# Edge steps of a graph kernel worked on quad by quad, with two constant products on TensorE behind each quad

## The chip, the cores and the metric

The kernel runs on one core of one Trainium2 chip. The metric is the device time of one execution in microseconds; three runs gave a median of 3668.02 us. The core's engines work through queues of their own and meet at semaphores: TensorE (PE) multiplies, VectorE (DVE) and ScalarE (ACT) work elementwise, GpSimd (POOL) here issues indirect DMAs, SyncE (SP) issues plain ones.

## The reference

12500 nodes with 256 features each and 212500 weighted edges, sorted by their destination. The output is the input with two residual parts added:

```python
# x: 12500 x 256; src, dst, edge_weight: 212500 edges, dst sorted
msgs = layernorm(x)[src] * edge_weight[:, None]
agg = segment_sum(msgs, dst, num_segments=12500)
x = x + agg @ W.T + b
H = gelu(layernorm(x) @ W1 + b1)                 # 1024 hidden values
probs = softmax(H @ Wg + bg)                     # 8 experts
e = argmax(probs)                                # one expert for each node
x = x + probs[e] * (H @ Wd[e] + bd[e])
```

All of it is float32.

## The kernel before

The kernel has three phases. Up to about 105 us it normalises the nodes, writes the table `xn_table` to memory and works out index tables. From there to about 3060 us it works on the edges, interleaved with the hidden part of the feed-forward; this is the phase that the change touches. The rest routes the nodes to experts and multiplies by `Wd`.

In the edge phase the edges are taken 128 at a time (a tile), 16 tiles to a step, 104 steps. A step has four quads of four tiles. The nodes are taken in 25 groups of 512. A table worked out on the chip, `steps_i`, says what comes next: an edge step (kind 0, 1 or 2, the section of the ring it reads) or a node group (kind 3), which starts when all edges of its nodes are summed. TensorE, VectorE and the others each run a loop over that table and branch on the kind; nothing but semaphores ties them together.

An edge step goes through four hands:

- GpSimd (`gather_section`, L382) issues one indirect DMA per tile (L387): 128 rows of the node table by source index, 128 KB, into `xring` (shown as `big`), which holds three sections of 16 tiles. Ahead of every eighth tile it waits on `s_edge_mm`, which TensorE raises by four behind each quad: the tiles that lay there three steps ago must have been read.
- TensorE (`gather_step`, L489) waits for the whole section, `s_gath[h]`. `partial(q)` multiplies the four tiles of a quad by narrow one-hot weights `sel_narrow`, 32 columns each, into `psR` or `psG` by turns (L499). `place_quad(q)` multiplies VectorE's copy of that, `parts`, with a one-hot `place` of 64 columns into `psE` (L507), once `s_parts` says that the copy is there.
- VectorE (`gather_step`, L845) makes `place` (L864), copies each quad out (`copy_parts`, L853), prepares the next step's one-hot weights (L814, L824) in between, and adds what was placed to the sums (`accumulate`, L860), once `s_placed` says so.
- A step whose tiles span too many nodes takes another branch, `wide == 1`, which works on each tile by itself.

A node group (TensorE's `messages`, `hidden`, `transpose_xn2`) multiplies the sums by `W` (L535), and the normalised group before it by `W1` in eight chunks (L557), whose products ScalarE passes through gelu (L450, waiting on TensorE's `s_h`); then products with the gate weights and transposes of the hidden values follow. Its `hidden` waits for gelu of chunk c-2 ahead of chunk c.

What runs ahead is limited by the ring of three sections, by two buffers each of `psR`/`psG`, `parts` and `psE`, and by the fixed order in each engine's queue.

Of the kernel before, what the change touches and what calls it, by code (L numbers as in the profile page):

```python
# [38 lines left out]
STEP_TILES = 16  # L39
NG = -(-EDGES // (P * STEP_TILES))  # L40
SECTIONS = 3
QUAD = 4
QUADS = STEP_TILES // QUAD
# [20 lines left out]
ROUNDS = NT // RING2  # L64
BATCH = 10
PM0 = 2 * BATCH
IOTA = max(P, STEPS, NB, NT)
PAD_ROW = N + (-N) % 64

# [21 lines left out]
def build(nc, x, srcT, dstT, wT, gnn_WT, gnn_b, W1, b1T, Wg, bg, Wd, bd, out):  # L91
    assert PAD_ROW + P <= NODES and NB % LN_ROWS == 0
    ctx = ExitStack()
    with ctx:
# [6 lines left out]
        def sem(name):  # L101
            return ctx.enter_context(nc.semaphore(name))
# [120 lines left out]
        s_staged = sem("staged")  # L223
        s_pass = sem("pool_waits_passed")
        s_pass_dve = sem("dve_waits_passed")
        s_gath = [sem(f"gathered{h}") for h in range(SECTIONS)]
        s_sel = sem("sel_ready")
        s_edge_mm = sem("edge_matmul_done")
        s_narrow_eq = sem("narrow_onehots")
# [139 lines left out]
        def _(pool):  # L369
# [12 lines left out]
            def gather_section(g):  # L382
                h = g % SECTIONS
                for j in range(STEP_TILES):
                    if j % (STEP_TILES // 2) == 0:
                        pool.wait_ge(s_edge_mm, g * STEP_TILES + STEP_TILES // 2 + j)
                    nc.gpsimd.indirect_dma_start(  # L387
                        out=xring[:, h * STEP_TILES + j, :], out_offset=None, in_=xn_dram[:, :],
                        in_offset=bass.IndirectOffsetOnAxis(
                            ap=src_i[:, g * STEP_TILES + j:g * STEP_TILES + j + 1], axis=0)  # L390
                    ).then_inc(s_gath[h], 16)

            for g in range(NG):
                gather_section(g)
# [84 lines left out]
        def _(pe):  # L479
# [8 lines left out]
            pe.wait_ge(s_tabs, 1)  # L488
            def gather_step(g, h):  # L489

                pe.wait_ge(s_gath[h], (g + (SECTIONS - h)) * STEP_TILES * 16 // SECTIONS)
                wide, = load_columns(quads_i[0:1, bass.ds(g, 1), 0:1].rearrange("a b c -> a (b c)"), PE, 1)
                with pe.If(wide == 0):
                    def partial(q):

                        pe.wait_ge(s_narrow, g * 2 + q // 2 + 1)
                        for j in range(QUAD):
                            t = h * STEP_TILES + q * QUAD + j
                            mm = nc.tensor.matmul(psQ[q % 2][j * LANES:(j + 1) * LANES, 0:C], sel_narrow[:, t, :],  # L499
                                                  xring[:, t, :], start=True, stop=True)  # L500
                        mm.then_inc(s_edge_mm, QUAD)

                    def place_quad(q):

                        pe.wait_ge(s_parts, g * QUADS + q + 1)
                        for k in range(KC):
                            mm = nc.tensor.matmul(psE[q % 2][:, k * NARROW:(k + 1) * NARROW],  # L507
                                                  parts[:, q % 2, k * P:(k + 1) * P], place[:, q, :],
                                                  start=True, stop=True)
                        mm.then_inc(s_placed, 1)  # L510

                    partial(0)
                    for q in range(1, QUADS):
                        partial(q)
                        place_quad(q - 1)
                    place_quad(QUADS - 1)
                with pe.If(wide == 1):
                    for j in range(STEP_TILES):
                        n = g * STEP_TILES + j
                        pe.wait_ge(s_sel, n + 1)  # L520

                        pe.wait_ge(s_acc, n + ACC0 - 1)
                        for k in range(KC):
                            mm = nc.tensor.matmul(psE[j % 2][:, k * P:(k + 1) * P],
                                                  xring[:, h * STEP_TILES + j, k * P:(k + 1) * P],
                                                  sel[:, j % S_RING, :], start=True, stop=True)
                        mm.then_inc(s_edge_mm, 1)
                    pe.sem_inc(s_placed, QUADS)
# [127 lines left out]
        def _(dve):  # L656
# [155 lines left out]
            def narrow_onehots(g, start, half):  # L812
                n = STEP_TILES // 2
                nc.vector.tensor_tensor(  # L814
                    selv[:, bass.ds(start + half * n * LANES, n * LANES)].rearrange("p (t n) -> p t n", n=LANES),
                    iota[:, 0:LANES].unsqueeze(1).to_broadcast([P, n, LANES]),
                    rel_f[:, bass.ds(g * STEP_TILES + half * n, n)].unsqueeze(2).to_broadcast([P, n, LANES]),
                    ALU.is_equal).then_inc(s_narrow_eq, 1)
# [26 lines left out]
            def gather_step(g):  # L845
# [3 lines left out]
                with dve.If(wide == 0):  # L849
# [18 lines left out]

                    copy_parts(0)
                    narrow_onehots(g + 1, start, 0)  # L870
                    copy_parts(1)
                    narrow_weights(g + 1, start, 0)
                    accumulate(0)
                    copy_parts(2)
                    narrow_onehots(g + 1, start, 1)
                    accumulate(1)
                    copy_parts(3)
                    narrow_weights(g + 1, start, 1)
                    accumulate(2)
                    accumulate(3)  # L880
                    dve.sem_inc(s_sel, STEP_TILES)
                with dve.If(wide == 1):
# [260 lines left out]
```

## Time and profile before

| what | value |
| --- | --- |
| median of three runs | 3668.02 us (3662.88 to 3682.67) |
| profiled execution, own time | 3667.7 us |
| its span, first to last instruction | 3665.7 us |
| mean granted TensorE clock | 0.687 of full speed |
| TensorE busy with products | 2059.8 us, 56% |
| GpSimd busy | 1826.4 us, 50% |
| VectorE busy | 1152.4 us, 31% |
| ScalarE busy | 443.2 us, 12% |

The span leaves out 2.0 us at the ends. A float32 product shows as two records in the profile, so the eight records of one partial product of a quad are its four tiles.
### The profile page before, as it was taken

How to read it: one execution, taken by the hardware profiler on the slowest of the kernel's cores; microseconds unless marked ns; L12 is line 12 of the kernel's file. 1: busy time of each engine (PE TensorE's matmuls, PEld its weight loads, DVE VectorE, ACT ScalarE, POOL GpSimd, SP SyncE). 2: the span in 40 equal slices, each digit the busy share in tenths (PEclk: the TensorE clock that was granted, in tenths of full speed). 3: DMA queues.
4: the chain of work that ended last, by engine and by line, in shares of the span. 5: the costliest groups of instructions: out<-in, count | busy, mean ns of one | idle time of the engine just before them, and what ended most of it. 6: DMA issues, size and time to landing. Idle time of an engine off the chain costs nothing.

```text
span 3665.7 us, 40719 instructions
## 1 busy us (share of the span) xinstructions
PE 2059.8 (56%) x10526; PEld 1319.5 (36%) x10527; DVE 1152.4 (31%) x3507; ACT 443.2 (12%) x847; POOL 1826.4 (50%) x1988
## 2 busy tenths in 40 slices
PE   0134555355545555455545544555355548599998
PEld 0122333233322332233223322333233324588887
DVE  8121333233323332233223322332233324733332
ACT  5000000000000000000000000000000002044443
POOL 1656555644465445654554465445654440055554
PEclk9655666566656666566556656666566658799999
DMA  9323332333333332333233333333333231455554
GB/s 359 88 84 98 104 104 86 111 102 100 102 91 107 99 102 84 110 104 100 81 113 100 100 88 112 99 99 96 99 103 103 80 92 63 155 181 183 182 181 139
DMA packets 153598, 420.31 MB, mean 115 GB/s; under 512 B 33320, under 2 KB 67499, under 8 KB 150880
## 3 DMA queue, kind: packets, MB, share of 16 engines
q0 software_dynamic: 100032, 300.27, 27.9%
q1 hardware_dynamic: 53536, 119.73, 8.8%
q8 instruction: 7, 0.11, 0.0%
q14 instruction: 23, 0.19, 0.0%
HBM read 328.02 MB, written 92.82 MB: 115 GB/s over the span
## 4 chain that ended last, share of the span: by engine, by line
PE 37%; another core or an unknown queue 27%; issue 22%; DVE 7%; DVEq 5%; ACT 1%; DMA 0%; POOL 0%; ACTq 0%; POOLq 0%
PE psH L557 9%; PE psE L507 6%; PE psA L638 3%; PE psH L638 2%; PE psG L638 2%; PE psE L638 2%; PE psA L578 2%; PE psR L499 2%; PE psG L499 2%; DVEq L301 2%; PE psA L535 2%; DVE rows L942 1%; DVEq L295 1%; PE psG L564 1%
## 5 line engine op out<-in xcount | busy, mean ns | idle before, releaser
L387 POOL DMA_INDIRECT big<-xn_table,src_i x1664 | 1594.0, 958 | 1405.5 <-PE psG L499 601.5
L507 PE MATMUL psE<-place,parts 128*128 128x64 f32 x1664 | 444.2, 432 | 1008.4 <-DVE parts L853 805.4
L507 PEld LDWEIGHTS psE<-place,parts 128*128 128x128 f32 x1664 | 380.3, 324 | 1267.4 <-DVE parts L853 897.0
L557 PE MATMUL psH<-xn2T,w 128*128 128x512 f32 x800 | 436.6, 703 | 126.6 <-issue 67.7
L450 ACT ACTIVATE hidT<-psH,b 128x512 f32<-128x512 f32 x200 | 136.1, 687 | 2430.2 <-PE psH L557 899.5
L499 PE MATMUL psR<-big,sel_narrow 128*32 128x256 f32 x1664 | 215.4, 609 | 284.0 <-issue 284.0
L557 PEld LDWEIGHTS psH<-xn2T,w 128*128 128x128 f32 x800 | 175.9, 226 | 351.3 <-issue 275.6
L860 DVE TENSOR_TENSOR big<-psE,big 128x128 f32 x416 | 121.4, 292 | 539.1 <-remote 268.4
L853 DVE COPY parts<-psR 128x256 f32<-128x256 f32 x208 | 88.0, 423 | 518.5 <-remote 458.8
L499 PE MATMUL psG<-big,sel_narrow 128*32 128x256 f32 x1664 | 215.7, 609 | 0.0
L864 DVE TENSOR_TENSOR place<-iota,shift_f 128x256 f32<-128x256 f32 x104 | 44.4, 427 | 448.0 <-issue 448.0
L401 POOL COPY stage<-rel_f 128x1 int32 (+1 forms) x105 | 19.3, 184 | 292.6 <-DVEq L1064 186.2
L942 DVE COPY rows<-psA 128x512 f32<-128x512 f32 x200 | 128.9, 687 | 100.3 <-PE psA L578 96.3
L499 PEld LDWEIGHTS psR<-big,sel_narrow 128*32 128x32 f32 x1664 | 41.5, 137 | 317.9 <-issue 305.6
L853 DVE COPY parts<-psG 128x256 f32<-128x256 f32 x208 | 87.4, 420 | 199.7 <-remote 91.7
L404 POOL DMA_INDIRECT rows<-row_table,stage x105 | 104.4, 994 | 86.9 <-POOL stage L401 85.2
L578 PE MATMUL psA<-ident,hidT 128*128 128x128 f32 x800 | 121.3, 285 | 18.3 <-DVE rows L942 18.0
L412 POOL DMA_INDIRECT out<-big,st_out x105 | 107.5, 1023 | 43.6 <-issue 30.5
L578 PEld LDWEIGHTS psA<-ident,hidT 128*128 128x128 f32 x800 | 84.1, 140 | 70.6 <-DVE rows L942 49.3
L535 PE MATMUL psA<-wt,aggs 128*128 128x256 f32 x400 | 98.3, 402 | 4.7 <-issue 4.7
L638 PE MATMUL psA<-big,hidT 128*128 x432 | 99.3, 383 | 0.0
L535 PEld LDWEIGHTS psA<-wt,aggs 128*128 128x128 f32 x400 | 82.8, 207 | 32.4 <-issue 21.1
(194 smaller groups left out, 2195.2 us busy)
## 6 DMA issues: line engine op xcount, KB each, us to landing
row_table<-rows SPq DMA_DIRECT2D x25, 2064.0 KB
big<-xn_table,src_i POOLq DMA_INDIRECT x1664
big<-in_x SPq DMA_DIRECT2D x10, 1280.0 KB, 17.5
xn_table<-big SPq DMA_DIRECT2D x10, 1280.0 KB, 13.8
big<-in_x SPq DMA_DIRECT2D x25, 512.0 KB
row_table<-big SPq DMA_DIRECT2D x25, 512.0 KB, 3.0
big<-in_Wd SPq DMA_DIRECT2D x8, 1024.0 KB, 12.0
hidT<-in_dstT SPq DMA_DIRECT2D x2, 840.0 KB, 31.0
```

Of the source, the lines that this page charges most:

```text
L387: nc.gpsimd.indirect_dma_start(out=xring[:, h * STEP_TILES + j, :], out_offset=None, in_=xn_dram[:, :], in_offset=bass.IndirectOffsetOnAxi ...
L412: nc.gpsimd.indirect_dma_start(out=out[:, :], out_offset=bass.IndirectOffsetOnAxis(ap=st_out[:, i:i + 1], axis=0), in_=ybuf[i], in_offset= ...
L450: nc.scalar.activation(hidT[:, c, :], psH[c % 2][:, :], ACT.Gelu, bias=b1[:, c:c + 1]).then_inc(s_gelu, 1)
L499: mm = nc.tensor.matmul(psQ[q % 2][j * LANES:(j + 1) * LANES, 0:C], sel_narrow[:, t, :], xring[:, t, :], start=True, stop=True)
L507: mm = nc.tensor.matmul(psE[q % 2][:, k * NARROW:(k + 1) * NARROW], parts[:, q % 2, k * P:(k + 1) * P], place[:, q, :], start=True, stop=True)
L535: mm = nc.tensor.matmul(psA[q // 2][:, (q % 2) * C:(q % 2 + 1) * C], aggs[:, k, q * P:(q + 1) * P], wt[:, k, :], start=(k == 0), stop=(k = ...
L557: mm = nc.tensor.matmul(psH[c % 2][:, :], w1[:, k, c * P:(c + 1) * P], xn2T[:, k, :], start=(k == 0), stop=(k == KC - 1))
L578: mm = nc.tensor.transpose(psA[i % 2][:, j * P:(j + 1) * P], hidT[:, 4 * half + j, q * P:(q + 1) * P], ident[:, :])
L638: mm = nc.tensor.matmul(psY2[i], hT2[i][:, c, :], wd[:, bass.ds(e8 + c, 1), :], start=(c == 0), stop=(c == HC - 1))
L853: nc.vector.tensor_copy(parts[:, q % 2, :], psQ[q % 2][:, 0:C]).then_inc(s_parts, 1)
L860: nc.vector.tensor_tensor(win, psE[q % 2][:, 0:KC * NARROW].rearrange("p (k n) -> p k n", k=KC), win, ALU.add).then_inc(s_acc, QUAD)
L942: nc.vector.tensor_copy(rows[:, q, C + half * 512:C + (half + 1) * 512], psA[i % 2][:, :]).then_inc(s_ev, 1)
```

## The change

Four things change, all in the edge steps.

1. The gathers of a section raise four semaphores, one for each quad, and TensorE waits for a quad's own ahead of its partial product. In the wide branch it waits for all four.
2. GpSimd waits for room ahead of every fourth tile in place of every eighth.
3. TensorE works on a quad to its end, partial product and then placing, before it takes the next. Behind each quad it runs two products of `ident` with 512 columns of `w1` into the `psE` buffer that the next quad will place into; nobody reads them.
4. VectorE adds each quad's placed sums ahead of the copy of the next quad.

```diff
+FILL = 2
...
-        s_gath = [sem(f"gathered{h}") for h in range(SECTIONS)]
+        s_gath = [[sem(f"gathered{h}_{q}") for q in range(QUADS)] for h in range(SECTIONS)]
...
-                    if j % (STEP_TILES // 2) == 0:
-                        pool.wait_ge(s_edge_mm, g * STEP_TILES + STEP_TILES // 2 + j)
+                    if j % QUAD == 0:
+                        pool.wait_ge(s_edge_mm, g * STEP_TILES + QUAD + j)
...
-                    ).then_inc(s_gath[h], 16)
+                    ).then_inc(s_gath[h][j // QUAD], 16)
...
-                pe.wait_ge(s_gath[h], (g + (SECTIONS - h)) * STEP_TILES * 16 // SECTIONS)
...
+                        pe.wait_ge(s_gath[h][q], (g + (SECTIONS - h)) * QUAD * 16 // SECTIONS)
...
-                    partial(0)
-                    for q in range(1, QUADS):
+
+                    def keep_busy(q):
+
+                        for _ in range(FILL):
+                            nc.tensor.matmul(psE[(q + 1) % 2][:, :], ident[:, :], w1[:, 0, 0:512], start=True, stop=True)
+
+                    for q in range(QUADS):
                         partial(q)
-                        place_quad(q - 1)
-                    place_quad(QUADS - 1)
+                        place_quad(q)
+                        keep_busy(q)
...
                     narrow_onehots(g + 1, start, 0)
+                    accumulate(0)
                     copy_parts(1)
                     narrow_weights(g + 1, start, 0)
-                    accumulate(0)
+                    accumulate(1)
                     copy_parts(2)
                     narrow_onehots(g + 1, start, 1)
-                    accumulate(1)
+                    accumulate(2)
                     copy_parts(3)
                     narrow_weights(g + 1, start, 1)
-                    accumulate(2)
                     accumulate(3)
```

On TensorE, the start of an edge step before. The first partial product goes to `psR`, the second to `psG`, and an ISA row or REGISTER_ALU row is a wait or its value.

```order
L499 MATMUL psR<-big,sel_narrow 32x256 x4
L499 MATMUL psG<-big,sel_narrow 32x256 x4
L505 ISA
L507 MATMUL psE<-place,parts 128x64 x2
L496 REGISTER_ALU
L499 MATMUL psR<-big,sel_narrow 32x256 x4
L505 REGISTER_ALU
L507 MATMUL psE<-place,parts 128x64 x2
L499 MATMUL psG<-big,sel_narrow 32x256 x4
```

And now, from the same place:

```order
L497 ISA
L500 MATMUL psR<-big,sel_narrow 32x256 x4
L506 ISA
L508 MATMUL psE<-place,parts 128x64 x2
L517 MATMUL psE<-w,ident 128x512 x2
L500 MATMUL psG<-big,sel_narrow 32x256 x4
L506 REGISTER_ALU
L508 MATMUL psE<-place,parts 128x64 x2
L517 MATMUL psE<-w,ident 128x512 x2
```

The second partial product stood directly behind the first, and now stands behind the first quad's placing and two products of `ident`.

On VectorE, the same step before, from the first copy (L853); L860 adds the placed sums.

```order
L853 COPY parts<-psR 128x256
L814 ISA
L814 TENSOR_TENSOR sel_narrow<-iota,rel_f 128x256
L852 REGISTER_ALU
L853 COPY parts<-psG 128x256
L823 ISA
L824 REGISTER_ALU
L824 TENSOR_TENSOR sel_narrow<-sel_narrow,w_f 128x256
L856 REGISTER_ALU
L858 REGISTER_ALU
L860 ISA
L860 TENSOR_TENSOR big<-psE,big 128x2x64
```

And now, where L861 is the copy and L868 the addition:

```order
L861 COPY parts<-psR 128x256
L822 ISA
L822 TENSOR_TENSOR sel_narrow<-iota,rel_f 128x256
L864 REGISTER_ALU
L866 REGISTER_ALU
L868 ISA
L868 TENSOR_TENSOR big<-psE,big 128x2x64
L860 REGISTER_ALU
L861 COPY parts<-psG 128x256
L831 ISA
L832 REGISTER_ALU
L832 TENSOR_TENSOR sel_narrow<-sel_narrow,w_f 128x256
```

The first addition stood behind the second copy and the weights of the next step, and now stands ahead of that copy.

## Rows read from the trace of the kernel before

**Rows 1.** page, part 2: granted TensorE clock in 40 slices, in tenths

```profile
PEclk9655666566656666566556656666566658799999
```

**Rows 2.** timeline, GpSimd: start, length, line, operation, [idle before <-releaser], in us

```profile
1039.24 0.95 POOL L387 DMA_INDIRECT big<-xn_table,src_i  x1 [3.27 <-remote]
...
1058.13 0.95 POOL L387 DMA_INDIRECT big<-xn_table,src_i  x1 [0.30 <-issue]
...
1062.33 0.94 POOL L387 DMA_INDIRECT big<-xn_table,src_i  x1 [3.25 <-remote]
```

**Rows 3.** timeline, TensorE, the same steady steps

```profile
1048.26 1.08 PE L499 MATMUL psR<-big,sel_narrow 128*32 128x256 f32 x8 [2.42 <-issue]
...
1062.48 1.11 PE L507 MATMUL psE<-place,parts 128*128 128x64 f32 x4 [12.29 <-DVE parts L853]
...
1063.53 1.08 PE L499 MATMUL psR<-big,sel_narrow 128*32 128x256 f32 x8
...
1066.60 1.97 PE L507 MATMUL psE<-place,parts 128*128 128x64 f32 x8
...
1071.53 1.08 PE L499 MATMUL psR<-big,sel_narrow 128*32 128x256 f32 x8 [2.96 <-issue]
```

**Rows 4.** timeline, VectorE, the same steps

```profile
1062.00 0.42 DVE L853 COPY parts<-psR 128x256 f32<-128x256 f32 x1 [5.00 <-remote]
...
1072.54 0.29 DVE L860 TENSOR_TENSOR big<-psE,big 128x128 f32 x1 [2.58 <-remote]
...
1085.07 0.42 DVE L853 COPY parts<-psR 128x256 f32<-128x256 f32 x1 [8.41 <-remote]
```

**Rows 5.** waits of VectorE: total us, times, longest us

```profile
DVE parts L853 <- remote: 550.5, 93, 19.8
```

**Rows 6.** timeline, a node group's hidden products on TensorE and ScalarE (overlapping windows)

```profile
1094.06 4.63 PE L557 MATMUL psH<-xn2T,w 128*128 128x512 f32 x5 [2.42 <-issue]
...
1094.06 7.70 PE L557 MATMUL psH<-xn2T,w 128*128 128x512 f32 x12 [2.42 <-issue]
...
1105.05 1.88 PE L557 MATMUL psH<-xn2T,w 128*128 128x512 f32 x4
...
1103.31 0.69 ACT L450 ACTIVATE hidT<-psH,b 128x512 f32<-128x512 f32 x1 [4.74 <-remote]
...
1107.59 0.69 ACT L450 ACTIVATE hidT<-psH,b 128x512 f32<-128x512 f32 x1 [3.60 <-PE psH L557]
```

**Rows 7.** stretches: length, busy us (instructions) per engine, granted clock, DMA share, GB/s

```profile
1062.30:1085.40 23.10, 8.02 (x48) 4.65 (x48) 4.59 (x14) 0.00 (x0) 15.19 (x16) 0.50 0.32 91
...
1106.60:1128.40 21.80, 16.97 (x97) 8.90 (x96) 13.68 (x40) 7.09 (x10) 0.00 (x0) 1.00 0.27 95
```

**Rows 8.** timeline, VectorE's first copy, last two steps; TensorE in the last step

```profile
106.27 0.43 DVE L853 COPY parts<-psR 128x256 f32<-128x256 f32 x1
...
3047.39 0.42 DVE L853 COPY parts<-psR 128x256 f32<-128x256 f32 x1
...
3058.81 0.42 DVE L853 COPY parts<-psR 128x256 f32<-128x256 f32 x1
...
3060.33 1.08 PE L499 MATMUL psR<-big,sel_narrow 128*32 128x256 f32 x8
...
3061.48 0.42 DVE L853 COPY parts<-psR 128x256 f32<-128x256 f32 x1 [0.55 <-PE psR L499]
```

**Rows 9.** timeline, behind a node group: VectorE's copies, TensorE's partials, GpSimd's first gather

```profile
1132.38 0.42 DVE L853 COPY parts<-psR 128x256 f32<-128x256 f32 x1
...
1243.92 0.64 PE L499 MATMUL psR<-big,sel_narrow 128*32 128x256 f32 x8 [0.91 <-issue]
...
1245.29 0.95 POOL L387 DMA_INDIRECT big<-xn_table,src_i  x1 [28.00 <-PE psG L499]
...
1253.85 1.08 PE L499 MATMUL psG<-big,sel_narrow 128*32 128x256 f32 x8
...
1256.20 0.42 DVE L853 COPY parts<-psG 128x256 f32<-128x256 f32 x1 [1.75 <-PE psG L499]
```

More of the change, by code:

```diff
@@ L510, in place_quad @@
                         mm.then_inc(s_placed, 1)
-                    partial(0)
-                    for q in range(1, QUADS):
+                    def keep_busy(q):
+                        for _ in range(FILL):
+                            nc.tensor.matmul(psE[(q + 1) % 2][:, :], ident[:, :], w1[:, 0, 0:512], start=True, stop=True)
+                    for q in range(QUADS):
                         partial(q)
-                        place_quad(q - 1)
-                    place_quad(QUADS - 1)
+                        place_quad(q)
+                        keep_busy(q)
                 with pe.If(wide == 1):
+                    for q in range(QUADS):
+                        pe.wait_ge(s_gath[h][q], (g + (SECTIONS - h)) * QUAD * 16 // SECTIONS)
                     for j in range(STEP_TILES):
```

## The prediction

> **What bounds the kernel now.** I read the 40 slices first, then the grouped waits of VectorE and GpSimd, then the timeline of one group of steps, engine by engine. The slices [rows 1] show TensorE's granted clock between 0.5 and 0.6 in the edge phase, where the routed end of the kernel has 0.7 to 0.9: TensorE has much idle time there. So the edge phase is a loop of waits, and the question is which one ends last.
>
> The reader should see the loop in one steady step. GpSimd issues 16 gathers with a pitch of 1.25 us, from 1039.24 to the end of the last at 1059.08, then stands idle 3.25 us and starts the next run at 1062.33 [rows 2]; the period is 1062.33 - 1039.24 = 23.09 us. TensorE starts the first partial product of a step at 1048.26, the second right behind it, about 2 us in all, and then sits 12.29 us idle until VectorE's copy of them, at 1062.48 [rows 3]. VectorE's copy starts only at 1062.00, after 5.00 us of idle time whose releaser the profile could not name ("remote") [rows 4]. The products had ended near 1050.2, so their completion reached VectorE some 12 us late and reached GpSimd at the same moment, 2.9 us after the last gather of the run ended (1062.00 - 1059.08). I call this a held completion. Once released, place and partial alternate, a place at 1062.48, a partial at 1063.53, and the last two places end at 1066.60 + 1.97 = 1068.57 [rows 3]: a released step is worked off in 6 us. The accumulates that fall later into the next run of gathers are late again: the one at 1072.54 had its place products finished at 1068.6 and waited 2.58 us [rows 4]. Summed, the copies wait 550.5 us on such a releaser, 93 times [rows 5].
>
> Three readings say what does not cause the hold. Gathers do not keep TensorE waiting: its idle time before the first partial of a step is 2.96 us of issue [rows 3]. TensorE's clock does not either: in a node group the 12 records from 1094.06 are three hidden chunks of four; the third ends at 1101.76, the second 4 x 0.43 = 1.7 us ahead of it, both at the full-clock pitch of the records from 1105.05 and with products queued behind them, and ScalarE starts on them at 1107.59 and 1103.31 [rows 6], 5.8 and 3.3 us late. And when no gather is in flight the hold is absent: in the last step the partial from 3060.33, 1.08 long, has its copy at 3061.48, 0.07 later, and the step before it passes from 3047.39 to 3058.81, 11.4 us, at the low clock [rows 8]. In a run of only 8 gathers (from 1245.29, so to 1255.0 by the pitch above) the copy comes at 1256.20, 1.2 us behind the run, where its product had ended at 1254.93 [rows 9]. So the hold grows with the length of the run of gathers and ends when the run stops for want of credit.
>
> **The sum of before.** First copies of 104 steps run from 106.27 to 3058.81 [rows 8]: 2952.5 us in 103 intervals. 25 of them hold a node group as well, such as 1085.07 to 1132.38 [rows 4, 9]; by the copies of all 25 their mean is 53.1 us, of which the last 41.4 lie behind the step's last place product. The other 78 share 2952.5 - 25 x 53.1 = 1625 us, 20.8 each: 25 that follow a node group at about 18.4, and 53 at about 21.9 (the steady ones 23.1).
>
> **The change, part by part.**
> *Finer waits on gathers.* TensorE waits for a quad and not for a section. The wait was already met, so this is worth 0; if the ring ran empty it would gain up to three quads' gathers, 12 x 1.25 = 15 us of one step.
> *Finer credit.* GpSimd now asks for one quad instead of two before each four gathers. In before, both partials of a pair come out back to back [rows 3], so the pair's credit lost nothing; in after it matters, since partials come singly. Worth 0 by itself.
> *TensorE's order.* Before, partial(q+1) stands ahead of place(q), so VectorE's copy of one quad lies under the products of the other. Now place(q), two fill products, and only then partial(q+1). One quad is a chain: partial, copy, place, fill. At full clock: partial 0.64 [rows 9], delivery 0.07 at best, copy 0.42, delivery 0.06 (1062.00 + 0.42 to 1062.48), place about 0.6 (1.05 at half clock, scaled as the partial's 1.08 to 0.64), fill. A 512-column product of the same shape is two records; four records of L557 at full clock have a pitch of (1.88 - 0.59)/3 = 0.43 [rows 6], so two fills are 1.72. Sum 3.5 us. At half clock: 1.08 + 0.07 + 0.42 + 0.06 + 1.05, and fills at (4.63 - 1.06)/4 = 0.89 per record [rows 6], 3.57: 6.25 us. With 2.4 us of issue ahead of a step, as ahead of the node group [rows 6], a step with no hold is 16.4 us or 27.4 us. The same step with no hold was 11.4 in the old order [rows 8], so order and fills cost 5 to 16 us of a step unless the holds go.
> *VectorE's order.* accumulate(q) now stands ahead of copy(q+1). Behind a late accumulate stand the next copy, and behind that TensorE's place and GpSimd's credit. In the old order only the last accumulates of a step were so placed.
> *Fills behind the last quad.* 25 node groups start 1.7 to 3.6 us later on TensorE.
>
> **What the holds do to the new chain.** After a release GpSimd has one credit, 4 gathers; the second quad's product ends 3.5 us later, early enough to be prompt, and brings 4 more; the third ends at about 7 us, inside a run of 8 that ends at 7 x 1.25 + 0.95 = 9.7, and by the 8-gather rows [rows 9] it comes 1.2 to 1.5 us after that, at 11.2. So two quads per 11.2 us, 5.6 each, 22.4 per step, against 21.9. The price of holding is not seen for runs of 4: below, it is 0 (a chain of 3.5); above, the full 2.9 us behind a run of 4 gathers (4.7), 7.6 per quad and 30 per step. I take 5.6, nearest to the 8-gather row.
>
> A node group's interval then holds 3 x 5.6 to the last quad, 1.1 for its copy and place, 1.7 of fill, and the group. The group is shorter with fewer gathers in flight: of ScalarE's two waits, 4.74 and 3.60 [rows 6], I let about 2 us of the mean 41.4 go: 39.4. Together 59.0 against 53.1: +5.9 x 25 = +148. The 53 steady steps: +0.5 x 53 = +27. The 25 steps behind a group start with a full ring and quiet gathers and stay at 18.4: 0. Last, the clock: TensorE is busy 2 x 3.0 in 11.2 us, 54%; the steps of before with 8.02 of 23.10 busy had 0.50, the node group with 16.97 of 21.80 had 1.00 [rows 7]. I let a fifth of the steady steps fall to 27.4: +5.0 x 0.2 x 53 = +53, between none of that (0) and all steps and groups at half clock. Sum +228; the profiled execution took 3667.7 (span 3665.7 and 2.0 outside it), the median is 3668.0, and the result 3895. Rounded down for the first quads behind a group, which may come earlier: 3880.
>
> The Trainium skill (TensorE: Matmul & The Clock Gate, Why this matters for your kernels) advises keeping TensorE busy without long gaps, so that it keeps its higher clock. That speaks for the fills, and this trace agrees that dense stretches reach 1.00; by that rule alone, with prompt completions, the time would be that of the first rival.
>
> **Rivals.**
> 1. *The fills cure the hold and keep the clock at 1.00.* Steps 16.4: 53 x (16.4 - 21.9) + 25 x (16.4 - 18.4) = -342; node intervals 10.5 + 1.1 + 1.7 + 39.4 = 52.7, -10: 3316 us. GpSimd could follow, 16 x 1.25 = 20 us per step with the group to catch up in. With half of the holds gone, about 3550. For it: the low clock of the steps, prompt completions in short runs. Against: the hold in the node group, with products queued behind. It decides from a step under about 18.5 us. Chance 0.27.
> 2. *Nothing moves.* The period stays one of 16 gathers and a drain, 23.0, and the longer tail ahead of a group is paid by the shorter hold in it: 3668. Under 0.5% either way, 18 us, is what this measurement cannot tell from no change. Chance 0.07.
> 3. *TensorE-bound at half clock.* Each quad 6.25: 53 x 5.5 + 25 x 9.0 + 25 x (18.8 + 1.5 + 3.6 + 39.4 - 53.1) = +771, 4440 us. Against: dense products raised the clock within the node group, from a pitch of 0.89 to 0.43 [rows 6]. Chance 0.08, with the cases near it from 4250.
> 4. *The forecast,* held completions at 5 to 6.5 us per quad: 3750 to 4250. Chance 0.58.
>
> **How the numbers follow.** Faster by over 0.5% is rival 1: 0.27. Same: 0.07. Slower: 0.58 + 0.08 = 0.66. A tenth is left out below 3430 (the cure in full) and under a tenth above 4260. The forecast's own range is 3750 to 4250.
>
> **What would show it.** The profile of after should have copies idle on "remote" in single quads, with runs of 4 to 8 gathers on GpSimd, steps of 22 to 25 us, and TensorE at mixed clock. Copies that follow their partials within 0.1 us and a clock row of 9s in the edge phase would show rival 1 and make me wrong. GpSimd idle at 1 us per 4 gathers with TensorE always busy at 0.50 would be rival 3. Intervals with a node group near 59 us would confirm the largest term, near 50 deny it.

## The result and the profile after

The changed kernel takes 3947.12 us (median of 10 runs, 3937.14 to 3956.88) against 3667.51 us of the kernel before beside it (10 runs, 3655.99 to 3683.17): a ratio of 1.0762, interval 1.0738 to 1.0785. The forecast was 3880, from 3430 to 4260. The profiled execution has a span of 3942.9 us, 277 more than before.

The page of the changed kernel: the granted clock in 40 slices, the chain that ended last by engine and by line, and the costliest new group (busy us, mean ns of one, idle time before).

```profile
PEclk9678888788778888888788778888888889899999
...
PE 49%; another core or an unknown queue 27%; DVE 8%; issue 8%; DVEq 7%; ACT 1%; DMA 0%; POOL 0%; ACTq 0%; POOLq 0%
PE psE L517 13%; PE psH L565 8%; PE psE L508 6%; DVEq L302 3%; PE psG L500 3%; PE psA L646 2%; DVE parts L861 2%; PE psE L646 2%; PE psH L646 2%; PE psG L646 2%; PE psA L543 2%; PE psA L586 2%; DVEq L296 2%; DVE rows L950 1%
...
L517 PE MATMUL psE<-w,ident 128*128 128x512 f32 x1664 | 1092.1, 792 | 0.0
```

The clock row answers to [rows 1]: the edge phase stands at 0.7 to 0.8 where it stood at 0.5 to 0.6, and the mean over the span went from 0.687 to 0.845. The products of the edge steps are faster on the mean (a placing record takes 335 ns where it took 432) and the kernel is slower. The fills (L517) are 1092.1 us of TensorE, and they are on the chain: they alone have 13% of it, and TensorE has 49%, 37% before by the profile page's same part. So a busier engine was bought with time of the loop.

VectorE's copies out of PSUM, grouped by what ended their wait (us in all, times, longest), answer to [rows 5]:

```profile
DVE parts L861 <- PE psG L500: 505.8, 148, 4.5
...
DVE parts L861 <- remote: 405.6, 121, 31.7
...
DVE parts L861 <- PE psR L500: 199.1, 98, 9.0
```

The waits on "remote", the held completions, fell from 550.5 to 405.6 us, but there are 121 of them in place of 93, and the waits for the partial product itself grew from 67.7 us (`psG`) and 83.7 us (`psR`) in before to 505.8 and 199.1 us. That growth is the new serial chain.

One steady step, TensorE first (start, length, line, operation, idle before), to set beside [rows 3]:

```profile
1114.64 0.64 PE L500 MATMUL psR<-big,sel_narrow 128*32 128x256 f32 x8 [1.88 <-issue]
...
1120.52 1.11 PE L508 MATMUL psE<-place,parts 128*128 128x64 f32 x4 [5.24 <-DVE parts L861]
...
1121.43 3.73 PE L517 MATMUL psE<-w,ident 128*128 128x512 f32 x4
...
1125.08 1.08 PE L500 MATMUL psG<-big,sel_narrow 128*32 128x256 f32 x8
...
1126.71 0.66 PE L508 MATMUL psE<-place,parts 128*128 128x64 f32 x4 [0.55 <-DVE parts L861]
```

The first partial of the step runs at 1114.64. Its placing comes only at 1120.52, and by then the clock has fallen: place takes 1.11 us and the fills 3.73. The second partial starts 4.56 us after that placing, at 1125.08. In before the second partial stood directly behind the first.

VectorE's four copies of that step and the first of the next, to set beside [rows 4]:

```profile
1120.04 0.42 DVE L861 COPY parts<-psR 128x256 f32<-128x256 f32 x1 [2.98 <-remote]
...
1126.23 0.42 DVE L861 COPY parts<-psG 128x256 f32<-128x256 f32 x1 [4.08 <-PE psG L500]
...
1129.78 0.42 DVE L861 COPY parts<-psR 128x256 f32<-128x256 f32 x1 [1.88 <-PE psR L500]
...
1135.05 0.42 DVE L861 COPY parts<-psG 128x256 f32<-128x256 f32 x1 [3.60 <-remote]
...
1143.77 0.42 DVE L861 COPY parts<-psR 128x256 f32<-128x256 f32 x1 [2.62 <-remote]
```

Copy to copy: 6.19, 3.55, 5.27 and then 8.72 to the next step; 23.73 in all. The 6.19 is a quad at half clock, and the 3.55 a quad at full clock, both as worked out ahead (6.25 and 3.5). The 5.27 has a hold in it (its idle time of 3.60 us ends by "remote"), and the 8.72 holds the end of the step and a second hold.

GpSimd in the same stretch, to set beside [rows 2]:

```profile
1120.28 0.94 POOL L388 DMA_INDIRECT big<-xn_table,src_i  x1 [2.39 <-remote]
...
1126.47 0.95 POOL L388 DMA_INDIRECT big<-xn_table,src_i  x1 [1.50 <-PE psG L500]
...
1140.68 0.95 POOL L388 DMA_INDIRECT big<-xn_table,src_i  x1 [0.30 <-issue]
...
1144.00 0.94 POOL L388 DMA_INDIRECT big<-xn_table,src_i  x1 [2.37 <-remote]
```

The run of 16 gathers has split into one of 4 (from 1120.28, ended by a wait of 1.50 us for the second quad) and one of 12 (from 1126.47 to 1141.63). The next copy came at 1143.77, 2.14 us behind that run. Over the whole kernel there are 97 runs of 4 and 94 of 12, if a pause of over 1.2 us ends a run; before there were 96 of 16.

The step behind a node group, TensorE and then VectorE:

```profile
1220.40 0.64 PE L500 MATMUL psR<-big,sel_narrow 128*32 128x256 f32 x8 [1.41 <-issue]
...
1226.70 1.12 PE L508 MATMUL psE<-place,parts 128*128 128x64 f32 x4 [5.66 <-DVE parts L861]
...
1227.61 3.73 PE L517 MATMUL psE<-w,ident 128*128 128x512 f32 x4
...
1231.27 1.08 PE L500 MATMUL psG<-big,sel_narrow 128*32 128x256 f32 x8
```

```profile
1225.89 0.43 DVE L872 TENSOR_TENSOR place<-iota,shift_f 128x256 f32<-128x256 f32 x1 [7.10 <-issue]
...
1226.23 0.42 DVE L861 COPY parts<-psR 128x256 f32<-128x256 f32 x1
...
1249.88 0.42 DVE L861 COPY parts<-psR 128x256 f32<-128x256 f32 x1 [2.86 <-remote]
```

The partial at 1220.40 runs at full clock (0.64). Then TensorE waits 5.66 us for VectorE, which spends 7.10 us on issue between the node group and the step. The clock is gone again when the placing comes (1.12) and the fills take 3.73. From copy to copy the step is 1249.88 - 1226.23 = 23.65 us, where these steps of before took 17.7 on the mean. The wait itself is not new. The same place before, VectorE and then TensorE:

```profile
1249.94 0.43 DVE L864 TENSOR_TENSOR place<-iota,shift_f 128x256 f32<-128x256 f32 x1 [7.14 <-issue]
...
1250.75 1.11 PE L507 MATMUL psE<-place,parts 128*128 128x64 f32 x4 [5.76 <-issue]
```

There too TensorE was idle for 5.76 us and placed at half clock, but no fills came behind, and the four quads overlapped.

The 103 intervals between first copies now sum to 3226.0 us (106.33 to 3332.30) against 2952.5 [rows 8]. Of these, 24 hold a node group: a mean of 54.7 us where it was 52.5, +53 us. The 24 steps behind a group went from 17.7 to 23.3, +134; the 54 others from 22.2 to 23.7, +81; the first interval, which holds no group, from 67.7 to 73.2, +5. That is +273 of the 277. Each interval can be cut at the end of the step's last placing (means in us, before and now):

| interval | first copy to last placing | from there to the next first copy |
| --- | --- | --- |
| 54 steady steps | 8.4, 16.2 | 13.8, 7.5 |
| 24 steps behind a group | 6.9, 15.2 | 10.8, 8.1 |
| 24 with a node group | 10.0, 16.0 | 42.5, 38.7 |

The worked part of a step grew by 6 to 8 us everywhere. In a steady step 6.3 of the 7.8 came back in what follows, behind a group only 2.7 of 8.3.

### The profile page after: what moved, and what is told of

The parts are those of the page before. It is cut to its first block, busy times and chain, and to the rows that moved or that the text cites. A ratio compares the mean times of both kernels' runs of the same rounds, so it can differ in the third digit from the quotient of the medians.

```text
span 3942.9 us, 44255 instructions
## 1 busy us (share of the span) xinstructions
PE 2802.1 (71%) x12190; PEld 1484.9 (38%) x12191; DVE 1162.4 (29%) x3507; ACT 442.5 (11%) x847; POOL 1834.0 (47%) x1988
## 4 chain that ended last, share of the span: by engine, by line
PE 49%; another core or an unknown queue 27%; DVE 8%; issue 8%; DVEq 7%; ACT 1%; DMA 0%; POOL 0%; ACTq 0%; POOLq 0%
PE psE L517 13%; PE psH L565 8%; PE psE L508 6%; DVEq L302 3%; PE psG L500 3%; PE psA L646 2%; DVE parts L861 2%; PE psE L646 2%; PE psH L646 2%; PE psG L646 2%; PE psA L543 2%; PE psA L586 2%; DVEq L296 2%; DVE rows L950 1%
## 5 line engine op out<-in xcount | busy, mean ns | idle before, releaser
L517 PE MATMUL psE<-w,ident 128*128 128x512 f32 x1664 | 1092.1, 792 | 0.0
L508 PE MATMUL psE<-place,parts 128*128 128x64 f32 x1664 | 336.1, 335 | 779.4 <-DVE parts L861 595.5
L508 PEld LDWEIGHTS psE<-place,parts 128*128 128x128 f32 x1664 | 271.9, 233 | 1018.1 <-DVE parts L861 787.2
L517 PEld LDWEIGHTS psE<-w,ident 128*128 128x128 f32 x1664 | 370.4, 246 | 290.8 <-issue 290.8
L565 PE MATMUL psH<-xn2T,w 128*128 128x512 f32 x800 | 366.9, 608 | 49.1 <-ACT hidT L451 32.5
L861 DVE COPY parts<-psG 128x256 f32<-128x256 f32 x208 | 88.3, 425 | 752.7 <-PE psG L500 505.8
L868 DVE TENSOR_TENSOR big<-psE,big 128x128 f32 x416 | 121.5, 292 | 431.1 <-PE psE L508 275.8
L565 PEld LDWEIGHTS psH<-xn2T,w 128*128 128x128 f32 x800 | 152.2, 195 | 253.8 <-issue 203.3
L500 PE MATMUL psR<-big,sel_narrow 128*32 128x256 f32 x1664 | 140.5, 411 | 132.7 <-issue 132.6
L861 DVE COPY parts<-psR 128x256 f32<-128x256 f32 x208 | 88.1, 424 | 402.8 <-PE psR L500 199.1
L500 PE MATMUL psG<-big,sel_narrow 128*32 128x256 f32 x1664 | 168.7, 486 | 0.0
L586 PE MATMUL psA<-ident,hidT 128*128 128x128 f32 x800 | 121.4, 285 | 17.9 <-DVE rows L950 17.9
L500 PEld LDWEIGHTS psG<-big,sel_narrow 128*32 128x32 f32 x1664 | 36.8, 122 | 233.3 <-issue 233.3
```

The source lines that it names most:

```text
L517: nc.tensor.matmul(psE[(q + 1) % 2][:, :], ident[:, :], w1[:, 0, 0:512], start=True, stop=True)
L565: mm = nc.tensor.matmul(psH[c % 2][:, :], w1[:, k, c * P:(c + 1) * P], xn2T[:, k, :], start=(k == 0), stop=(k == KC - 1))
L586: mm = nc.tensor.transpose(psA[i % 2][:, j * P:(j + 1) * P], hidT[:, 4 * half + j, q * P:(q + 1) * P], ident[:, :])
L861: nc.vector.tensor_copy(parts[:, q % 2, :], psQ[q % 2][:, 0:C]).then_inc(s_parts, 1)
L868: nc.vector.tensor_tensor(win, psE[q % 2][:, 0:KC * NARROW].rearrange("p (k n) -> p k n", k=KC), win, ALU.add).then_inc(s_acc, QUAD)
```

## The experiments

Each kernel was timed beside the kernel before on the same chip. The kernel before itself took 3602 to 3605 us in three of these jobs and 3677 in the fourth, and 3668 in that of the result; why is open. The ratios are against the before of the same job, and a comparison across jobs is named as such. The traces of the kernels before and after come from the job of the result, so what is set beside them below is such a comparison. "Late copies" below are worked out from the trace: copies that start more than 0.3 us after both their partial product and VectorE's preceding instruction had ended.

### Without gathers

The kernel before, and then the changed one, with the gathers of the first three steps only; the later steps read the same three sections.

```diff
-            for g in range(NG):
+            for g in range(SECTIONS):
                 gather_section(g)
...
-                pe.wait_ge(s_gath[h], (g + (SECTIONS - h)) * STEP_TILES * 16 // SECTIONS)
+                pe.wait_ge(s_gath[h], STEP_TILES * 16)
```

> The kernel before with the gathers of the first three steps only; every later step reads the same three sections (so the sums are of other rows). Theory (completions are held by gathers in flight): every step is like the last one, 11.4 us at half clock, and a node group interval about 6.6 + 38: 78 x 11.4 + 25 x 45 = 2014 in place of 2952, so 2730 us. Rival (the hold is TensorE's own, from idling or the low clock): steps stay near 23 and the time over 3500.

> The changed kernel with the gathers of the first three steps only. Theory: without holds the chain of quads stands bare, 4 x 3.5 + 2.4 = 16.4 us a step at full clock, node group intervals about 52: 78 x 16.4 + 25 x 52 = 2579, so 3300 us, some 550 slower than the kernel before without gathers. Rival (fills shorten the chain through the clock): within 100 us of the kernel before without gathers.

Measured: 2700.4 us and 3472.3 us (one run each). For the kernel before without gathers, VectorE's copies and additions have these waits (us in all, times, longest):

```profile
DVE big L860 <- PE psE L507: 193.2, 412, 0.6
...
DVE parts L853 <- remote: 11.4, 1, 11.4
```

All 412 are at most 0.6 us long. The late copies sum to 30 us (two of them) against 615 us in before, and both, like the one addition that waited on "remote" (9.3 us), lie in the first step: the 48 gathers that are left run until 139.7 us there, and behind the copy at 146.9 there is no late one. So the hold comes and goes with the gathers in one and the same run: the 2700 was within 1.1% of the 2730 expected, and the rival, that TensorE holds its own completions when it idles, is out.

The changed kernel without gathers is 772 us slower than the kernel before without them; the 550 expected was too little. Its 78 steps without a node group have a mean of 18.9 us, not 16.4. TensorE in one of them:

```profile
1105.19 1.12 PE L508 MATMUL psE<-place,parts 128*128 128x64 f32 x4 [1.25 <-DVE parts L861]
...
1106.10 3.73 PE L517 MATMUL psE<-w,ident 128*128 128x512 f32 x4
...
1109.76 1.08 PE L500 MATMUL psG<-big,sel_narrow 128*32 128x256 f32 x8
```

Even with no hold the clock falls at the border of two steps: the place behind it takes 1.12 us and the fills 3.73. The first placing of a step is at half clock in 80 of the 104 steps. This shows two things. The change costs 772 us of bare chain, of which 277 appear with gathers. In the bare steps the part from first copy to last placing grew from 6.6 to 14.4 us, the same 7.8 as in the steady steps with gathers, and the rest of the step stayed at 4.6; with gathers that rest was 13.8 us before and shrank by 6.3. So most of the longer chain lies in time that the holds took in the old order. And the first rival's 16.4 us was reached only in the shortest steps (16.0): mostly the fills don't keep the clock through the border of a step.

### Half of the gathers

The kernel before with every second gather left out; its tiles keep old rows.

```diff
                 for j in range(STEP_TILES):
+                    if j % 2:
+                        continue
...
-                pe.wait_ge(s_gath[h], (g + (SECTIONS - h)) * STEP_TILES * 16 // SECTIONS)
+                pe.wait_ge(s_gath[h], (g + (SECTIONS - h)) * STEP_TILES * 8 // SECTIONS)
```

> The kernel before with every second gather left out (its tiles keep old rows). Theory (the period is the run of gathers and its drain): a run of 8 is 9.7 us and its drain 1.3, about the 11.4 of a step without gathers: steps of 11.4 to 13, time 2750 to 2900. Rival (a fixed delay of the hold, whatever the run): steps of 16 and more, over 3100.

Measured: 2786.5 us (one run), 86 above no gathers at all. The steady steps have a mean of 12.8 us and the late copies sum to 32 us. Half the gathers remove not half of the held time but nearly all of it, as the short wait behind a run of 8 [rows 9] let one expect.

### No fills, and one

The changed kernel with `FILL = 0` and with `FILL = 1`.

> The changed kernel without its two fill products. Theory (hold and chain): a quad is then partial 1.08, copy 0.42, place 1.05 and 0.15 of delivery, 2.7 us at half clock, so the four quads fit into the quiet part of a run and the step falls back to one run of 16 gathers and its drain, 23.1 us; with a tail of about 9 us ahead of a node group: 3680 us, between 3650 and 3740. Rival A (the quad order itself is the loss and the fills pay part of it back through the clock): slower than with fills, over 3950. Rival B (the fills are the whole loss): 3668, not to be told from before.

> The changed kernel with one fill product behind each quad in place of two. Theory: each quad 0.9 us (full clock) to 1.8 us (half clock) shorter, but with more idle time the clock is lower; steps between those of no fill and of two, and the time between them too, about 3780 to 3850. Rival (a threshold in the clock below which fills only cost): at or above the time with two fills.

Measured without fills: 3800.8 us, 1.0552 (1.0523 to 1.0582); with one: 3928.6, 1.0673 (1.0655 to 1.0690); with two it was 1.0762. Every fill makes it slower, so rival A of the first expectation and the rival of the second (one fill no better than two) are out, though one fill took more than the 3780 to 3850 expected. And without fills the kernel is 5.5% slower than before, and not 0.3% as expected; rival B, that the fills are the whole loss, is out as well. TensorE without fills in one steady step, and VectorE's copies:

```profile
1115.06 1.08 PE L500 MATMUL psR<-big,sel_narrow 128*32 128x256 f32 x8 [3.19 <-issue]
...
1123.53 1.11 PE L508 MATMUL psE<-place,parts 128*128 128x64 f32 x4 [7.39 <-DVE parts L861]
```

```profile
1123.05 0.42 DVE L861 COPY parts<-psR 128x256 f32<-128x256 f32 x1 [3.87 <-remote]
...
1125.73 0.42 DVE L861 COPY parts<-psG 128x256 f32<-128x256 f32 x1 [0.56 <-PE psG L500]
```

The first partial at 1115.06 is copied only at 1123.05, held as in before, and the second partial comes after that, 2.68 us copy to copy, as worked out. Steady steps are 22.9 us, where the kernel with the finer waits alone (below, same job) has 22.7. What grew against that kernel are the 24 intervals with a node group (50.6 to 54.0 us, +82) and the steps behind one (18.1 to 19.8, +39): together 121 of the 132 us between the two traces. These are the places where the holds do not hide a longer chain.

From no fill to two, by traces of two jobs: 54 steady steps from 22.9 to 23.7 (+44), steps behind a group from 19.8 to 23.3 (+85), group intervals from 54.0 to 54.7 (+16). With 2 us of the first interval that is +147. The ratios, 1.0552 and 1.0762, give only some 77 us, so part of the 147 may be the difference of the jobs; how it divides between the kinds of steps is the safer reading.

### The fills in the old order

The kernel before with two 512-column products behind each placing, into a bank free in the edge steps; one wait per node group keeps it free.

```diff
+                    def keep_busy():
+
+                        for _ in range(2):
+                            nc.tensor.matmul(psA[0][:, :], ident[:, :], w1[:, 0, 0:512], start=True, stop=True)
...
                         place_quad(q - 1)
+                        keep_busy()
                     place_quad(QUADS - 1)
+                    keep_busy()
```

> The kernel before, with two 512-column products of the same constants behind each quad's placing, into a bank that the edge steps don't use (one wait of TensorE per node group is added so that the bank is free). Semaphores and orders are those of before. Theory: the fills add 4 x 1.9 to 3.6 us to the worked part of a step; the first two partials of the next step then end at 18 to 24 us into a run of gathers and not at 10, still near its end at 20: steady steps 23 to 26 us, node group intervals +3 to +10: 3750 to 3950. Rival A (fills pay through the clock): below 3660. Rival B (fills are the whole loss): the same 3947 as the changed kernel.

Measured: 3757.1 us, 1.0420 (1.0395 to 1.0445), with clock 0.853. TensorE across the border of two steps:

```profile
1093.18 1.94 PE L515 MATMUL psA<-w,ident 128*128 128x512 f32 x4
...
1095.45 0.64 PE L499 MATMUL psR<-big,sel_narrow 128*32 128x256 f32 x8 [0.34 <-issue]
...
1107.41 1.12 PE L507 MATMUL psE<-place,parts 128*128 128x64 f32 x4 [10.89 <-DVE parts L861]
```

The fills end at 1095.1 and the next step's partials follow at full clock, but TensorE then waits 10.89 us for a held copy and the place at 1107.41 is at half clock again. So the fills cost in the old order too, within the 3750 to 3950 expected, and the hold stands with TensorE freshly busy.

### The finer waits alone, and VectorE's order alone

The first has the change's semaphores per quad and room per quad in the old orders; the second has only the change's order of VectorE.

> The kernel before with the finer waits alone: a semaphore per quad for the gathers, room asked for per quad. Theory: nothing, 3668 within 0.5%, since the gathers are never waited for and the pair's partials come back to back. Rival (finer credit breaks the runs and moves the hold): runs of fewer than 16 gathers and steps other than 23.1, either way by over 1%.

> The kernel before with VectorE's new order alone (each addition ahead of the next copy). Theory: the second copy waits for one placing more, 1.1 to 1.7 us in a released step, all of it under the next run of gathers; steady steps stay 23.1, the tail ahead of a node group grows by 1 to 3 us: 3668 to 3740. Rival (each late addition now holds back a copy and the credit behind it): steps of 24 and more, over 3760.

Measured: 3678.3 us, 1.0227 (1.0186 to 1.0268), and 3580.5 us, 0.9931 (0.9908 to 0.9955). Both differ from what was expected. VectorE's order alone is a small gain of 0.7%. Its waits (us in all, times, longest):

```profile
DVE big L860 <- remote: 470.5, 70, 22.8
...
DVE parts L853 <- remote: 284.4, 56, 9.2
```

Against the trace of before, the copies' held waits fell from 550.5 to 284.4 us and the additions' rose from 268.4 to 470.5: much of the hold moved from the copies, behind which TensorE stands, to the additions. Some of its steps took only 12.6 us.

The finer waits are less clear. In the trace the steps are as in the trace of before (22.7 us in steady steps against 22.2, 2947.4 us between the first and last first copy against 2952.5), and 3678 lies within 0.3% of the 3668 and 3677 that the kernel before took in other jobs. Yet beside it the kernel before took 3605. Whether the finer room takes away something that the old kernel has in some jobs only, or whether its +2.3% is such a difference of jobs, stays open: the kernel before was not traced there. Within this job the ratios go from 1.0227 with the finer waits to 1.0552 with both new orders added, 3.3% more. TensorE's order without VectorE's was not run, so this share belongs to both together.

### Slower gathers

If a held completion waits for a backlog that gathers build up, gathers that come more slowly should build none. A pause is a copy of one column on GpSimd and a wait for it.

```diff
                     ).then_inc(s_gath[h], 16)
+                    if j % 4 == 4 - 1:
+                        done = (g * STEP_TILES + j) // 4 + 1
+                        nc.gpsimd.tensor_copy(stage[:, 1, 0:1], src_i[:, 0:1]).then_inc(s_pause, 1)
+                        pool.wait_ge(s_pause, done)
```

> The kernel before, with a pause of GpSimd behind every fourth gather: a copy of one column and a wait for it, about 1 us, so 16 gathers take some 24 us in place of 20.1. Theory A (the hold is a backlog: in before it ends 2.9 us behind a run of 16 gathers and 1.2 to 1.5 behind one of 8, some 0.18 us per gather, so gathers that come slower than that leave none): completions are prompt while gathers run, GpSimd runs on under the node groups, and the edge phase nears 104 x 24 = 2500 us in place of 2952: 3200 to 3350. Theory B (any gather in flight holds, whatever the spacing): the run is 4 us longer and so is every step: 27 us, over 3950. Theory C (nothing but the gathers' own time counts): about 3668 + 53 x 1 = 3720.

> The same with a pause behind every eighth gather: 16 gathers in some 22.1 us, 1.38 us each, close to the 1.43 at which the backlog of theory A would just not grow. A: between before and the pause behind every fourth, 3300 to 3600. B: steps of 25 us, over 3800. C: 3668.

> The changed kernel with the pause behind every fourth gather. A: without holds its chain is that of the changed kernel without gathers, 19.1 us a step on the mean (3472 us in all), or GpSimd's 24 us a step where that is longer, with the node groups hidden in part: 3470 to 3650, slower than the kernel before with the same pause. B: each quad's run of 4 gets a pause in which its hold ends, little changes: 3947 within 2%. C: 3990.

Measured: 3706.2 us, 1.0299 (1.0228 to 1.0370); 3720.3, 1.0340 (1.0301 to 1.0378); and for the changed kernel 3954.9, 1.0985 (1.0949 to 1.1022). GpSimd and VectorE with the pause behind every fourth gather:

```profile
1055.25 0.20 POOL L395 COPY stage<-src_i 128x1 int32<-128x1 int32 x1
...
1055.72 0.98 POOL L388 DMA_INDIRECT big<-xn_table,src_i  x1 [0.27 <-POOL stage L395]
...
1085.72 0.98 POOL L388 DMA_INDIRECT big<-xn_table,src_i  x1 [4.19 <-remote]
```

```profile
1075.92 0.29 DVE L865 TENSOR_TENSOR big<-psE,big 128x128 f32 x1 [7.88 <-remote]
...
1085.01 0.29 DVE L865 TENSOR_TENSOR big<-psE,big 128x128 f32 x1 [8.80 <-remote]
```

The copy and its wait take 0.47 us (1055.25 to 1055.72) and replace an issue gap of 0.30, so the dose was 0.17 us per four gathers and not 1. These three say little on the theory; nor is it a proof of theory C that the two lie within 1.5% of its 3720 and 3668. They do show that GpSimd's runs became longer, to 24 and 32 gathers, with steps of some 40 us. The first of the two additions shown waited 7.88 us and came while the run of gathers was still going, the second came 3.5 us behind its end (1081.5): a hold can end within a run. So two more copies were added to the pause:

```diff
+                        for i in range(3):
+                            done = (g * STEP_TILES + j) // 4 * 3 + i + 1
+                            nc.gpsimd.tensor_copy(stage[:, 1, 0:1], src_i[:, 0:1]).then_inc(s_pause, 1)
+                            pool.wait_ge(s_pause, done)
```

> The kernel before, with three chained copies behind every fourth gather. One copy and its wait turned out to take 0.47 us and not 1, 0.17 more than the issue gap that it replaces, so the two earlier pauses made 16 gathers only 0.7 us longer and were no test of theory A. Here four gathers take 4.7 + 3 x 0.47 = 6.1 us, 1.53 each, above the 1.43 of the backlog. A: holds under 2 us, steps between the 11.4 of no gathers and the 24.5 of GpSimd, GpSimd running on under the node groups: 104 x 24.5 = 2550 us of edge phase, 3250 to 3400. B (any gather in flight holds): 24.5 + 2.9 = 27.4 us a step, over 3900. C (holds end only where GpSimd runs out of room, but the runs between are as long as the ring lets them be, as the 40 us steps of the pause behind every fourth had it): 3650 to 3900.

Measured: 3186.0 us, 0.8851 (0.8819 to 0.8883), the fastest of the kernels that do the whole work; by the two ratios that is 18% below the changed one of another job. GpSimd, VectorE's first copies of two steps, the chain by engine, and TensorE's wait for gathers:

```profile
1051.34 0.95 POOL L388 DMA_INDIRECT big<-xn_table,src_i  x1 [0.30 <-issue]
...
1052.30 0.68 POOL L396 COPY stage<-src_i 128x1 int32<-128x1 int32 x3
...
1053.25 0.97 POOL L388 DMA_INDIRECT big<-xn_table,src_i  x1 [0.27 <-issue]
```

```profile
1075.05 0.42 DVE L859 COPY parts<-psR 128x256 f32<-128x256 f32 x1
...
1086.48 0.42 DVE L859 COPY parts<-psR 128x256 f32<-128x256 f32 x1
```

```profile
POOL 58%; issue 21%; PE 18%; DVE 1%; DMA 1%; DVEq 0%; SPq 0%; POOLq 0%; ACT 0%; ACTq 0%
```

```profile
PE psR L505 <- DMA big<-xn_table,src_i: 580.8, 51, 17.8
```

The three copies and their waits stretch the distance between the gathers at 1051.34 and 1053.25 to 1.91 us, and four gathers take mostly 5.7 to 6.2 us, 5.9 at the median. With that, two steps follow each other at 11.43 us (1075.05 to 1086.48), the length of a step without gathers, while gathers run. Late copies sum to 73 us. GpSimd now has 58% of the chain and runs on under the node groups, and TensorE waits 580.8 us for gathers, for which it never waited before. The 3250 to 3400 expected by theory A was even too high; theories B and C are out. So gathers 1.25 us apart come too fast: 0.17 us more per four was not enough, some 0.9 us more was, and what lies between was not tried. Nor was a pause of the same length made in another way.

## Why the forecast came out as it did

**The direction and the reason held.** The forecast said that completions are held by gathers in flight, that the fills would not cure this, and that the serial quad would lie on the path. The kernel without gathers shows the first, the fills in the old order the second, the changed kernel without gathers the third. The prices of a quad, 3.5 and 6.25 us, were met by 3.55 and 6.19.

**That 3880 lay near 3947 is partly luck.** The terms of the sum missed in opposite ways: the node groups came out at +53 where +148 stood, the steps behind them at +134 where 0 stood, the steady steps at +81 where +80 stood, and the first interval added 5. Rounding down from 3895 for quicker first quads behind a group went the wrong way.

**The steps behind a node group failed.** They were costed at nothing, "start with a full ring and quiet gathers and stay at 18.4". They went from 17.7 to 23.3, the largest term. TensorE's idle time and the half clock at their start were there before (5.76 us, a placing of 1.11); what the term left out is the serial chain behind them, four quads one after the other with a first fill of 3.73 us, which the forecast itself priced at 5 to 16 us of a step. Without fills the step was 19.8.

**The hold per pair was mis-sized.** Two quads per 11.2 us were forecast, each pair alike, and 22.4 us a step, plus a fifth of the steps at 27.4. In the step shown the pairs took 9.74 and 13.99 us, the runs of gathers became 4 and 12, not 8 and 8, and in 41 of the 54 steady steps one quad was at half clock and three at full: 23.7 us a step, 24.95 at most. So the +80 for the steady steps (+27 and +53) was met without either part of it being right.

**The node groups were too dear, and one was miscounted.** Only 24 intervals hold a node group, with a mean of 52.5 us; the 25th group lies behind the last step, and the 67.7 us counted with them is the first interval, into which a run of 56 gathers reaches. From 59.0 forecast to 54.7 measured there are 4.3 us: the first copy to the last placing took 16.0 where 17.9 was taken, and fills and group 38.7 where 1.7 + 39.4 was.

**The finer waits at 0** agree with the steps in the traces, and not with the ratio in their own job; this stays open. VectorE's order was expected to cost up to 2% alone, and alone it is a gain of 0.7%.

**Rivals.** The first, that the fills cure the hold and keep the clock, failed in both halves: 121 held copies are left, and even without gathers the clock falls in 80 of 104 steps. The Trainium skill (TensorE: Matmul & The Clock Gate, Why this matters for your kernels) asks for TensorE without long idle gaps; the clock agreed with it in the mean (0.687 to 0.845) and the time did not, since the fills stand in the chain that the clock was to shorten.

The tail of TensorE's semaphore is not the hold. By the Trainium skill (TensorE: Matmul & The Clock Gate, The cost: per-tile semaphore tail) completion costs about 25 ns, 4.7 per tile and 26.3 per increment, which for four tiles and one increment is an estimate of 70 ns. The trace agrees where no gather is in flight, 0.07 us [rows 8]; with gathers it was some 12 us.

## What to carry to other kernels

When an engine is seen idle and at a low clock, find what it waits for before filling its time: work put into a loop of hand-overs lengthens the loop, and a higher clock did not pay for it here. A wait that the profile can't name can be tested by removing the traffic around it: a run of each kernel without the gathers priced both bare chains. And a feeder that is faster than it need be can cost more than a slower one: spacing GpSimd's gathers by a fifth made this kernel 11% faster.

## What was not expected of the hardware

TensorE's completions reached VectorE and GpSimd some 12 us late in a steady step, and ScalarE 3.3 and 5.8 us [rows 6], while GpSimd's gathers of 128 rows came at 1.25 us each. When four of them took 5.9 us, 341 of VectorE's 416 copies came within 0.3 us of what they waited for. Half as many gathers per step had nearly the same effect.

The ends of products are modelled in the profile, but the trace also keeps the times at which semaphores were raised. In before, the first two partial products of a step end 0.85 us apart. Where the first copy was held by over 2 us and both raises are kept (66 steps), the two came within 0.1 us of each other in 50, such as at 1061.98 and 1062.07; in the last step, unheld, they came 0.85 us apart. Four tiles take 0.64 us even at full clock, so the second product cannot have been worked off between two such raises. It points to completions that are held, not to slow products; what holds them stays open. One copy of a column on GpSimd with a wait for it took 0.47 us.
